# Expert-weight merges beside the token scatters, result gathers in the eleventh decode tile, and a decode that pauses until the queries are quantised

**Trace summary.** The page is one execution under the profiler, slowest core; times in us unless marked ns, Lnnn a source line. Parts: engine busy times, 40 slices in busy tenths (PEclk is TensorE's granted clock), DMA queues, the critical chain, the costliest instruction groups (busy, mean ns, idle before and its releaser), DMA issues.

```text
span 2180.2 us, 37598 instructions
## 1 busy us (share of the span) xinstructions
PE 1834.0 (84%) x13990; PEld 1179.2 (54%) x13990; DVE 1562.1 (72%) x2705; ACT 1106.6 (51%) x1692; POOL 1808.4 (83%) x1167
## 2 busy tenths in 40 slices
PE   3888888599999807768888888888888889999997
PEld 1333354244444405536665656565666667777775
DVE  5888855566653438979999999999999574333333
ACT  3666611111111101369999999999999321112120
POOL 7999970899999988999999999999999999994000
PEclk9999965899999957779999999999999999999998
DMA  3444511834444335121011010110110011000002
GB/s 116 143 149 168 184 57 44 263 114 133 123 137 168 102 92 187 30 54 28 29 43 31 29 28 29 42 32 28 29 57 12 11 39 39 8 34 32 13 0 77
DMA packets 102398, 159.75 MB, mean 73 GB/s; under 512 B 43632, under 2 KB 45696, under 8 KB 101456
## 3 DMA queue, kind: packets, MB, share of 16 engines
q1 hardware_dynamic: 91856, 123.55, 17.8%
q0 software_dynamic: 10368, 33.83, 4.8%
HBM read 96.92 MB, written 58.33 MB: 71 GB/s over the span
## 4 chain that ended last, share of the span: by engine, by line
DVE 39%; PE 27%; POOL 18%; ACT 8%; issue 5%; DMA 1%; SPq 1%; DVEq 0%; ACTq 0%
DVE sc L1648 28%; POOL pick L539 10%; PE PS L283 6%; PE PS L285 6%; PE PS L284 6%; POOL dec L557 6%; ACT pr L1017 4%; PE PS L617 3%; DVE pt L1661 2%; ACT pr L1023 2%; PE PS L736 1%; POOL xs_scratch L569 1%; ACT PT L1030 1%; PE PS L723 1%; POOL dec L539 1%
## 5 line engine op out<-in xcount | busy, mean ns | idle before, releaser
L539 POOL TENSOR_SCALAR pick<-ix,lut 128x512 f32<-128x512 int32 (+1 forms) x495 | 1008.4, 2038 | 39.0
L557 POOL TENSOR_TENSOR dec<-dec,pick 128x512 f32<-128x512 f32 (+1 forms) x495 | 629.2, 1271 | 34.3
L1648 DVE TENSOR_SCALAR_CACHE_REDUCE sc<-PS,nsq 128x1024 f32<-128x1024 f32 x512 | 634.7, 1277 | 7.4 <-PE PS L921 7.4
L1178 ACT ACTIVATE ei<-sc,nb 128x2048 int16<-128x2048 f32 x256 | 522.4, 2041 | 20.3 <-DVE nb L1653 18.7
L921 PE MATMUL PS<-KS,QS 96*128 96x512 bf16 x1024 | 312.5, 387 | 91.5 <-DVE sc L1648 65.0
L932 PEld LDWEIGHTS PS<-idb,ei 128*128 128x128 bf16 x4096 | 244.6, 98 | 101.5 <-ACT ei L1178 39.1
L932 PE MATMUL PS<-idb,ei 128*128 128x128 bf16 x4096 | 274.0, 219 | 16.4 <-ACT pt L1186 15.1
L1186 ACT COPY pt<-PS 128x512 int32<-128x512 int32 x448 | 249.5, 617 | 0.3 <-PE PS L932 0.3
L945 PEld LDWEIGHTS PS<-VK,pt 128*128 128x128 f16 x4096 | 140.1, 96 | 60.2 <-issue 0.6
L1066 ACT COPY xT<-PS 128x512 f32<-128x512 f32 x39 | 22.9, 586 | 282.9 <-PE PS L796 282.9
L1096 ACT ACTIVATE sg<-PS 128x512 f32<-128x512 f32 (+1 forms) x44 | 26.3, 598 | 272.6 <-PE PS L285 272.6
(11 more groups left out here) (219 smaller groups left out, 3068.4 us busy)
## 6 DMA issues: line engine op xcount, KB each, us to landing
xs_scratch<-WM SPq DMA_DIRECT2D x39, 256.0 KB, 3.8
XN<-xs_scratch SPq DMA_DIRECT2D x39, 256.0 KB, 3.0
WM<-in_gup SPq DMA_DIRECT2D x8, 1024.0 KB, 7.6
ix<-in_idx POOLq DMA_DIRECT2D x30, 256.0 KB, 3.2
w_scratch<-dec POOLq DMA_DIRECT2D x30, 256.0 KB, 2.4
WR<-w_scratch SPq DMA_DIRECT2D x5, 1536.0 KB, 6.5
kt_scratch<-X SPq DMA_DIRECT2D x48, 128.0 KB, 3.1
KS<-kt_scratch SPq DMA_DIRECT2D x48, 128.0 KB, 2.7
```

What stands on the lines that cost most here:

```text
L539: return nc.gpsimd.tensor_scalar(dst, here, float(j), lut[:, j:j + 1], ALU.is_equal, ALU.mult)
L557: nc.gpsimd.tensor_tensor(value, value, pick[:, j % 3, 0:n], ALU.add).then_inc(S["pool_own"], 1)
L1178: nc.scalar.activation(ei[:, k % 2], sc[:, k % 4], ACT.Exp, bias=nb[:, k % 4:k % 4 + 1], scale=-1.0, accum_out=es[:, par, q:q + 1]).then_i ...
L1648: nc.vector.tensor_scalar(sc[:, k % 4, half * 1024:(half + 1) * 1024], score_slot(half), nsq[:, par, q:q + 1], FMAX, ALU.mult, ALU.min, ac ...
```

**Old kernel.**

- time, median of 3: 2180.75 us (2178.68 to 2187.38)
- profiled execution: 2182.28 us, span 2180.2 us, granted clock 0.934
- busy over the span: TensorE 1834.0, VectorE 1562.1, ScalarE 1106.6, GpSimd 1808.4 us
- 15 to 285 us, attention 0: TensorE 205.66, VectorE 213.14, ScalarE 166.97, GpSimd 256.35 us busy of 270
- 320 to 380 us, merges and routing: TensorE 49.55, VectorE 33.99, GpSimd 1.05 us busy of 60
- 520 to 700 us, experts: TensorE 178.57, VectorE 104.82, GpSimd 171.81 us busy of 180
- 805 to 955 us, queries: TensorE 95.39, VectorE 124.00, GpSimd 136.67 us busy of 150
- the experts' last result is sent to DRAM: issued at 760.44 us
- attention 1, first scores copied: 955.00 us
- ScalarE takes the last MLP group's weights: 2101.23 us

**Computes.**

```python
x = x + attn0(layernorm(x), ctx)        # 4 sequences; heads of 64, attention over channels x context
xf = layernorm(x)                       # mixture of experts: 8 experts, top 2, LoRA on gate, up and down
logits = xf @ gate_weight.T + xf @ (2.0 * lora_B @ lora_A).T
w, sel = top_k(softmax(logits), 2);  w = w / w.sum(-1)
gup = xf @ gate_up + 2.0 * lora(xf);  h = silu(gates) * up
x = x + sum_k w[k] * (h @ down + 2.0 * lora(h))[sel[k]]
q = fake_quant((layernorm(x) @ Wq + bq) / sqrt(32), per head row)       # 16 heads of 32
k, v = fake_quant(ctx @ Wkv + bkv)      # k per head row, v per channel
x = x + fake_quant_unsigned(softmax(q @ k.T)) @ v @ Wp + bp
xn = layernorm(x)                       # weights are lut[idx], 16 values, 3 x 1376 x 512 indices
x = x + (silu(xn @ lut[gate_idx].T) * (xn @ lut[up_idx].T)) @ lut[down_idx].T
```

**Change tried.** Seven things are done. (1) In attention 0 ScalarE computes step m's exponentials in step m, not step m + 1's. (2) The 48 merges leave the logits and are done after the routing, beside the scatters, with 2 key tiles (`KFRONT`) in place of 6; 14 are now between slots. (3) The gathers are issued in decode tile 11 before value 9, not in tile 12 before value 1. (4) After the last gather GpSimd waits until all 16 query tiles are quantised (`q_ints`) before it decodes on. (5) The output weights' high part is made by ScalarE behind query tile 10 and the low part by VectorE behind tile 12, not after tile 15. (6) The first two heads' keys are loaded behind query tile 12, and only their queries at the end. (7) `yg` has another place in memory, and the values' scale is copied to `rvq` first.

```diff
--- before.py
+++ after.py
@@ -45,7 +45,7 @@
 YB = 8
 VSCALE = 2 * NT + 2
 XB = 4
-KFRONT = 6
+KFRONT = 2
 MOE_BELOW = 59904
 XT_BELOW = 71680
 LUT = 16
@@ -168,6 +168,7 @@
             onesr = sb(s, "onesr", [P, P], F32R)
             bpr = sb(s, "bpr", [P, 2, D], F32R)
             with ExitStack() as s2:
+                yg = sb(s2, "yg", [P, YB, TOPK, D], F32)
                 bq = sb(s2, "bq", [P, D], F32)
                 bqr = sb(s2, "bqr", [P, 2, D], F32R)
                 CT = sb(s2, "CT", [P, 2, D], F32)
@@ -177,11 +178,11 @@
                 qp = sb(s2, "qp", [P, 2, D], BF16)
                 qsc = sb(s2, "qsc", [P, 2, H1], F32)
                 qts = sb(s2, "qts", [P, 2, D], BF16)
+                rvq = sb(s2, "rvq", [P, D], F32)
                 vii = sb(s2, "vii", [P, 2, D], I16)
                 wr = sb(s2, "wr", [P, DC, D], F32)
                 wH0 = sb(s2, "wH0", [P, DC, D], F32R)
                 wL0 = sb(s2, "wL0", [P, DC, D], F32R)
-                yg = sb(s2, "yg", [P, YB, TOPK, D], F32)
                 bp = sb(s2, "bp", [P, D], F32)
             with ExitStack() as s2:
                 KS = sb(s2, "KS", [P, 2, T], BF16)
@@ -391,7 +392,7 @@
             sp.dma_start(kB, a["bkv"][0:D].partition_broadcast(P)).then_inc(S["bias_in"], 16)
             for t in range(KFRONT):
                 k_ctx(t + 2)
-                if 0 < t < KFRONT - 1:
+                if t:
                     k_save(t - 1)
 
             def slots_in(j):
@@ -402,7 +403,6 @@
             sp.wait_ge(S["x_sorted"], 16 * TOPK * NT)
             for j in range(XB - 1):
                 slots_in(j)
-            k_save(KFRONT - 2)
             weight_in(vW, "Wkv", D, "wv_in")
             sp.wait_ge(S["merged"], E * WPARTS)
             v_ctx(0)
@@ -440,25 +440,31 @@
             for q in range(4):
                 sp.dma_start(VF[:, 4 * q:4 * q + 4], v_d[4 * q:4 * q + 4].rearrange("t p d -> p t d")).then_inc(S["vf_in"], 16)
             weight_in(wr[:], "Wp", 0, "wp_in")
+            def keys_in(h, par):
+                for k in range(3):
+                    sp.dma_start(KS[HD * k:HD * (k + 1), par:par + 1], kt_d[k:k + 1, bass.ds(h * HD, HD)].rearrange("a d n -> d a n")).then_inc(S[f"head_in{par}"], 16)
+
+            def queries_in(h, par):
+                for k in range(3):
+                    sp.dma_start(QS[HD * k:HD * (k + 1), par:par + 1], qt_d[bass.ds(h * HD, HD)].rearrange("(a d) n -> d a n", a=1)).then_inc(S[f"head_in{par}"], 16)
+
+            def values_in(h, par):
+                sp.dma_start(VK[:, par:par + 1].rearrange("p a t d -> p a (t d)"),
+                             VI[:, bass.ds(h, 1)].rearrange("p a t d -> p a (t d)")).then_inc(S[f"vh_in{par}"], 16)
+
             for t in range(NT):
                 sp.wait_ge(S["qt_out"], t + 1)
                 sp.dma_start(qt_d.rearrange("(c p) n -> p c n", p=P)[:, :, t * P:(t + 1) * P],
                              qts[:, t % 2].rearrange("p (c n) -> p c n", c=DC)).then_inc(S[f"qt_saved{t % 2}"], 16)
+                if t == 3 * NT // 4:
+                    sp.wait_ge(S["combined"], NT)
+                    for par in range(2):
+                        keys_in(par, par)
             for par in range(2):
                 sp.wait_ge(S[f"qt_saved{par}"], 16 * NT // 2)
+            queries_in(0, 0)
+            queries_in(1, 1)
             sp.wait_ge(S["wp_ready"], 2)
-
-            def head_in(h, par):
-                for k in range(3):
-                    sp.dma_start(KS[HD * k:HD * (k + 1), par:par + 1], kt_d[k:k + 1, bass.ds(h * HD, HD)].rearrange("a d n -> d a n")).then_inc(S[f"head_in{par}"], 16)
-                    sp.dma_start(QS[HD * k:HD * (k + 1), par:par + 1], qt_d[bass.ds(h * HD, HD)].rearrange("(a d) n -> d a n", a=1)).then_inc(S[f"head_in{par}"], 16)
-
-            def values_in(h, par):
-                sp.dma_start(VK[:, par:par + 1].rearrange("p a t d -> p a (t d)"),
-                             VI[:, bass.ds(h, 1)].rearrange("p a t d -> p a (t d)")).then_inc(S[f"vh_in{par}"], 16)
-
-            head_in(0, 0)
-            head_in(1, 1)
             sp.wait_ge(S["v_cast"], NT)
             values_in(0, 0)
             values_in(1, 1)
@@ -467,7 +473,8 @@
                     sp.wait_ge(S["s_full"], 2 * UNROLL * j + 2 * NT * (par + 1))
                     sp.wait_ge(S[f"head_in{par}"], 96 * j + 96)
                     sp.sem_inc(S["sp_passed"], 1)
-                    head_in(2 * j + 2 + par, par)
+                    keys_in(2 * j + 2 + par, par)
+                    queries_in(2 * j + 2 + par, par)
                     sp.wait_ge(S["pv_done"], UNROLL * j + NT * (par + 1))
                     sp.wait_ge(S[f"vh_in{par}"], 16 * j + 16)
                     values_in(2 * j + 2 + par, par)
@@ -579,8 +586,9 @@
                     for k in range(TOPK):
                         gp.indirect_dma_start(out=yg[:, t % YB, k], out_offset=None, in_=ys_d,
                                               in_offset=bass.IndirectOffsetOnAxis(ap=slot[:, k, t:t + 1], axis=0)).then_inc(S[f"yg_in{t % YB}"], 16)
-
-            between = {5: (6, sort_tokens), 12: (1, results_in)}
+                gp.wait_ge(S["q_ints"], NT)
+
+            between = {5: (6, sort_tokens), 11: (9, results_in)}
             for k in range(full + len(CHUNKS)):
                 decode(k, between.get(k))
 
@@ -726,20 +734,8 @@
             token_turn(0)
             token_turn(1)
             pe.wait_ge(S["gW_ready"], 1)
-            pe.wait_ge(S["lora_in"], 32)
-
-            def merge0(n):
-                e, c = MERGES[n]
-                rows = slice(2 * R * (e // 2), 2 * R * (e // 2) + 2 * R)
-                if n >= 4:
-                    pe.wait_ge(S["merged"], n - 3)
-                nc.tensor.matmul(bank((2, 3, 6, 7)[n % 4]), lA[rows, c * P:(c + 1) * P], lB[rows, e % 2, 0 if c < DC else 1],
-                                 start=True, stop=True).then_inc(S["merge_done"], 1)
-
             for t in range(NT):
                 logits(t)
-                for n in range(3 * t, 3 * t + 3):
-                    merge0(n)
                 if t + 2 < NT:
                     token_turn(t + 2)
 
@@ -748,17 +744,20 @@
             nc.tensor.matmul(bank(0)[:, 0:NT * E], tri[:], chosen, start=True, stop=True)
             nc.tensor.matmul(bank(0)[:, NT * E:2 * NT * E], ones[:], chosen, start=True, stop=True).then_inc(S["counted"], 1)
 
-            def k_project(t, v=0):
-                pe.wait_ge(S[f"c_in{t % 2}"], 16 * (t // 2) + 16)
-                if v:
-                    pe.wait_ge(S["v_added"], v)
-                if t == 0:
-                    pe.wait_ge(S["wk_in"], 16)
-                else:
-                    pe.wait_ge(S["kf_ready"], t)
-                for c in range(DC):
+            pe.wait_ge(S["lora_in"], 32)
+            def k_project(t, v=0, parts=range(DC)):
+                if parts[0] == 0:
+                    pe.wait_ge(S[f"c_in{t % 2}"], 16 * (t // 2) + 16)
+                    if v:
+                        pe.wait_ge(S["v_added"], v)
+                    if t == 0:
+                        pe.wait_ge(S["wk_in"], 16)
+                    else:
+                        pe.wait_ge(S["kf_ready"], t)
+                for c in parts:
                     m = nc.tensor.matmul(bank(5), kC[:, t % 2, c * P:(c + 1) * P], kW[:, c], start=(c == 0), stop=(c == DC - 1))
-                m.then_inc(S["k_done"], 1)
+                if parts[-1] == DC - 1:
+                    m.then_inc(S["k_done"], 1)
 
             def k_turn(t):
                 pe.wait_ge(S["kp_ready"], t + 1)
@@ -782,11 +781,19 @@
                     m = nc.tensor.matmul(bank(5), vC[:, t % 2, c * P:(c + 1) * P], vW[:, c], start=(c == 0), stop=(c == DC - 1))
                 m.then_inc(S["v_done"], 1)
 
-            pe.wait_ge(S["merged"], E * WPARTS)
-            for t in range(KFRONT):
-                k_project(t)
-                if t:
-                    k_turn(t - 1)
+            k_project(0)
+            for n, (e, c) in enumerate(MERGES):
+                if n in (8, 12, 16, 20):
+                    k_project(1, parts=[n // 4 - 2])
+                if n == 28:
+                    k_turn(0)
+                rows = slice(2 * R * (e // 2), 2 * R * (e // 2) + 2 * R)
+                if n >= 4:
+                    pe.wait_ge(S["merged"], n - 3)
+                if n == 3:
+                    pe.wait_ge(S["slots_ready"], 1)
+                nc.tensor.matmul(bank((2, 3, 6, 0)[n % 4]), lA[rows, c * P:(c + 1) * P], lB[rows, e % 2, 0 if c < DC else 1],
+                                 start=True, stop=True).then_inc(S["merge_done"], 1)
 
             def slot_turn(j):
                 pe.wait_ge(S[f"xs_in{j % XB}"], 16 * (j // XB) + 16)
@@ -1029,10 +1036,8 @@
                     act.wait_ge(S["pv0_done"], t - 1)
                 nc.scalar.copy(PT[:, t % 2, 0, :, c * P:(c + 1) * P], bank(4).rearrange("p (l q) -> p l q", l=DC)).then_inc(S["pt_a"], 1)
 
-            exp0(0)
             for m in range(4 * NT):
```

(65 more changed lines are left out.)

**After the run.** Change in run time: -3.8%.

The changed kernel takes 2099.07 us (median of 4, 2097.42 to 2100.51) against 2180.13 us: a ratio of 0.9622, 95% interval 0.9599 to 0.9644, 81 us less. Its profiled execution has a span of 2097.0 us, 83.2 less than before's 2180.2.

What follows compares the result with a forecast made beforehand. GpSimd's order of work was taken to bound the kernel up to the gathers, then VectorE, attention 1 and TensorE. Gains of 71, 17 and 6 us sum to 94 (2087 us); some 11 back gives 2098, range 2074 to 2130.

Steps and rivals of the forecast that it cites:

- 71 us up to the gathers: Front of the kernel, to the first gather: gathers start about 71 us earlier than at 794.97 us.
- 11 given back at the end: Last MLP: the paused decode ends near 2018 us, weights are wanted near 2007, costing some 11 us after transfers.
- Slots ready 62 us earlier: Before the scatters: savings more than cover GpSimd's idle 62 us; scatters start when decode reaches them, near 317 us.
- the new order of exponentials: Attention 0: ScalarE's 78.3 us wait for transposes mostly goes, VectorE's 213 busy us set the floor, about 40 us less.
- logits without merges: Logits before the slots: without merges they lose another 30 us.
- The slower way that I named: Attention 0: exposed reciprocals' latency adds some 60 us, paused decode holds up last MLP, about 2195 us; slower 0.04.
- The experts: Expert stage: starts about 61 us earlier; four more key tiles between slots cost full TensorE about 18 us.
- The gathers at 724 us: First gather: last result in DRAM near 720 us, GpSimd already in tile 11, start about 71 us before 794.97.
- The pause: Query stage: two additions take 0.75 us without decode, 1.83 and 1.06 beside it; gain about 17 us.
- Weights and keys made ready earlier: Query stage: making weights and keys ready earlier gives about 6 us.

**Why the prediction was right, and which of its steps were off.**

It forecast 2098 us; 2099.07 were measured. Its parts were 71 us up to the gathers, 17 and 6 in the query stage, and 11 given back at the end, 83 in all; the traces show 73.0, 24.3 and 13.6, and 0.5 lost in attention 1, 83.2 in all. That the total agrees within 1 us is partly luck: inside these parts misses cancel, and the 17 us came from other instructions than forecast.

**The main cause** is that GpSimd issues the gathers 73 us earlier, because it no longer waits 62 us for the routing on its way there and has them 31 us of decode further ahead in its order. GpSimd works in program order, and its order set the front of the kernel before: it stood idle 62 us until the routing gave the slots, and it reached the gathers at 795 us, when the experts' last result had been sent off since 760. In the changed kernel the slots come at 316.8 us, 3 us before the decode gets to the scatters, and GpSimd reaches the gathers at 708.5 us, waits 13.5 us for the experts' last result, and starts them at 722.0, 73 us earlier. The query stage behind them is 24 us shorter, so attention 1 starts 97 us earlier. At the end 13.6 us are given back, mostly because the paused decode delivers the last weights late.

**Slots ready 62 us earlier: right, with one term too large and one too small.** I put 40 us on the new order of exponentials and 30 on logits without merges. Attention 0 lost 32.4, not 40. I had let VectorE's 213 busy us set its pace; VectorE was busy 212.1 of the 240 us from 15 to 255 us, and TensorE's weight loads for the transposes still waited 46.1 us for ScalarE's scaled exponentials. That cost nothing, because the decode was not there sooner, with 3 us to spare. The slower way that I named, that the new order exposes the reciprocals' latency, did not come: VectorE's reciprocals in attention 0 waited 6.2 us in all. With the old order of exponentials put back alone the kernel took 2123.58 us, some 24 more. The other term came out as 29.4 (61.8 less 32.4), but only in sum: the logits lost about 36, and the routing behind them grew from 14.1 to 20.5 us, since the decode now runs beside it.

**The experts: right.** They start 57 us earlier (61 forecast) and take 15.5 us longer (18 forecast), for four key tiles that moved between their slots, where TensorE is full (339.6 us busy of the 347 from 375 to 722). With the merges and key tiles put back alone, scatters came 26.4 us later but gathers only 14.3, since the changed kernel's GpSimd had waited 13.5 us there for the longer experts, and the kernel took 2114.69 us.

**The gathers at 724 us: right.** They start at 721.96, and GpSimd waits for the experts there, not the experts' results for GpSimd. With the gathers put back into tile 12 they started 17.8 us later, yet only about 9 of it were left in the span, because the decode that was done before them was then not in the way at the end. That kernel took 2108.28 us, and its ratio's interval (0.9639 to 0.9665) meets the changed kernel's, so this part's gain is shown by the trace and not surely by the times.

**The pause: right in size on both sides, wrong in its source, small in sum.** Forecast were 17 us in the query stage, from two additions of gathered rows for each tile, taken to need 1.83 and 1.06 us beside the decode and 0.75 without it; those durations for all 16 tiles would give 22 (16 times 1.39). Without the pause that stretch took 18.2 us more, and VectorE was busy 21.8 us more in it. But the additions account for only 4.1 of these 21.8, as half of those beside the decode were not slowed. The three TENSOR_SCALARs of each tile account for 11.5; the one that scales 16 columns took 0.55 us in the mean in place of 0.18. That the size came out right is luck. The additions, with both inputs in SBUF, took 0.73 to 0.75 us in the pause and up to 1.83 beside the decode, in the kernel before up to 2.44, while the multiplication that reads one input from PSUM kept its 0.69 us. The Trainium skill, SBUF — State Buffer, section Who interferes with whom, says that an instruction of VectorE with two SBUF inputs contends with a GpSimd instruction that reads SBUF, and one with at most one, outside the two-port modes, does not; these durations agree. The slowed TENSOR_SCALARs read one tensor from SBUF; whether they ran in such a mode no row shows. The price was forecast as 11 us: TensorE waited 9.2 us in the last groups for weights. Without the pause the kernel took 2104.55 us, ratio 0.9643 (0.963 to 0.9656) against 0.9622 (0.9599 to 0.9644) with it; the traces differ by 4 us, and whether that is real stays open.

**Weights and keys made ready earlier, forecast 6 us: reached at its place, with a price left out.** From the last quantised query to the first scores copied 15.7 us became 9.7, the 6 us. But the low part of the weights and of the bias now stands in VectorE's query loop, 2.27 and 0.67 us there, which I did not count; by that estimate the net is about 3. This part was not run alone, and neither was the new place of the buffer for gathered rows with the copy of the values' scale.

**Not foreseen: the output projection.** From the last scores of attention 1 to the first product of the last MLP the changed kernel takes 93.4 us, the kernel before 89.5. That is 3.9 of the 13.6 us that the stretch behind attention 1 grew; the other 9.7 come later, mostly from the 9.2 us of waiting for weights. In this stretch lie 20 us at a granted clock of 0.83, where the kernel before had 1.00. In them TensorE stood 2.03 us for a tile that VectorE delivered late, after an instruction of 1.87 us beside the decode that took 0.16 at this place before, and right behind that wait the clock was 0.51. Without the pause the kernel shows the same: a wait of 3.87 us and 20 us at 0.76. In the four other traces the longest such wait there was 1.0 us or less, and the clock stayed at 1.00. That the wait brought the clock down is read from this order, and was not tested. It is not tied to the pause, as the kernel without it has it too.

**What sets the end now.** The decode restarts at 848.0 us, takes 1171 us, and the kernel ends 78 us after its last chunk is sent off. With the exponentials put back and with the merges put back, that last distance is 78.5 and 78.3 us. Without the pause it is 167 us, and the chain runs through attention 1 again. So attention 1 is off the critical path of the changed kernel: the decode that the pause pushed back is on it.

**What to carry to other kernels.**

An engine that works through a long background job in program order holds up every short task placed within it; place such a task where its input arrives, and look at which of the two waits there: its idle time before the task, or the age of the input. When a background job is paused so that another engine runs faster, count its remaining work to the end: a pause that wins 18 us where it stands can lose most of it where the job's last result is wanted. Measure over the whole stage which instructions the pause makes faster, not on two rows alone. And a part that leaves one stage for another counts only by the difference of the two: moving the merges and key tiles freed 26 us ahead of the scatters and brought 14.

**What the runs showed of the hardware that was not expected.**

A running decode on GpSimd slows VectorE's smallest instructions too. The routing is a chain of some 50 dependent operations of 0.15 to 0.5 us. It took 14.1 us with GpSimd idle and 20.5 us beside the decode; most of its operations kept their time, and a few took up to 1.89 us. Two timelines of VectorE show the same multiplication of 16 columns, both inputs in SBUF; in the changed kernel, beside the decode:

```profile
303.81 1.82 DVE L1410 TENSOR_TENSOR wk<-rm 128x16 f32<-128x16 f32 x1
```

and with the old order of exponentials, while GpSimd waited for the slots:

```profile
333.49 0.17 DVE L1412 TENSOR_TENSOR wk<-rm 128x16 f32<-128x16 f32 x1
```

That is 1.65 us more. GpSimd's timeline in the changed kernel shows where this delay ends:

```profile
304.33 1.26 POOL L564 TENSOR_TENSOR dec<-dec,pick 128x512 f32<-128x512 f32 x1
```

VectorE's instruction ends at 305.63 us, GpSimd's at 305.59. The four operations of the routing that were lengthened most (to 0.92, 1.23, 1.82 and 1.89 us) all end within 0.2 us of the end of such a TENSOR_TENSOR of the decode. One of them is a copy with a single input in SBUF (1.89 us at 306.95 in place of 0.18), so these delays are not confined to instructions with two inputs there. Why they end with this instruction of the decode, and not with its other, was not tested.
